# Two heads in one quadrant of 32 PSUM rows in a decoder layer's attention, with the output weights repacked during the state-space scan

**Trace summary.** The page is one execution under the profiler, slowest core; times in us unless marked ns, Lnnn a source line. Parts: engine busy times, 40 slices in busy tenths (PEclk is TensorE's granted clock), DMA queues, the critical chain, the costliest instruction groups (busy, mean ns, idle before and its releaser), DMA issues.

```text
span 183.8 us, 4333 instructions; the slowest of 8 cores (182.9 to 183.8 us)
## 1 busy us (share of the span) xinstructions
PE 166.8 (91%) x1623; PEld 118.6 (65%) x1623; DVE 133.9 (73%) x279; ACT 112.0 (61%) x263; POOL 58.5 (32%) x108
## 2 busy tenths in 40 slices
PE   7898998679799886999999899999898999999994
PEld 2445575346356454645677476877676998989994
DVE  3796649999999999974479994777037964366552
ACT  3579699999986544010489675859476537325220
POOL 6496091999466476621174000000000000000000
PEclk9999799999999999999999999999999999999999
DMA  3760889200000000023411100000000000000000
GB/s 83 176 211 0 202 289 321 113 0 0 0 4 0 0 0 0 4 42 49 38 31 22 36 1 5 4 1 4 6 0 4 0 3 4 4 2 16 4 0 14
DMA packets 5402, 7.77 MB, mean 42 GB/s; under 512 B 2443, under 2 KB 4997, under 8 KB 4997
## 3 DMA queue, kind: packets, MB, share of 16 engines
q1 hardware_dynamic: 4973, 7.30, 15.0%
q10 hardware_dynamic: 408, 0.20, 0.6%
HBM read 6.36 MB, written 0.13 MB: 35 GB/s over the span
## 4 chain that ended last, share of the span: by engine, by line
PE 53%; DVE 12%; issue 7%; ACT 3%; POOL 1%; DVEq 0%; POOLq 0%; ACTq 0%
PE ps L1868 8%; PE ps L1883 8%; PE ps L1601 4%; DVE hs L1102 4%; PE ps L1788 3%; PE ps L1777 3%; DVE wy L1122 3%; PE ps L1764 3%; PE ps L1794 2%; PE ps L1752 2%; DVE nm L1227 2%; PE ps L1814 2%; ACT hs L907 1%; PE ps L1839 1%; PE ps L1826 1%
## 5 line engine op out<-in xcount | busy, mean ns | idle before, releaser
L1102 DVE TENSOR_TENSOR_SCAN hs<-dA,ps 128x1024 f32<-128x1024 f32 x16 | 36.3, 2276 | 2.9 <-PE ps L1568 2.9
L787 ACT ACTIVATE dA<-dts,a_neg 128x255 f32<-128x255 f32 x64 | 27.2, 500 | 4.8 <-DVE hs L1102 4.3
L1478 PE MATMUL ps<-busy 128*128 128x512 bf16 x72 | 20.3, 407 | 1.2 <-DVE dA L1049 1.2
L1601 PE MATMUL ps<-wy,ident 128*128 128x512 f32 x42 | 20.2, 593 | 0.0
L1122 DVE TENSOR_TENSOR wy<-hs,ps 128x1024 f32<-128x1024 f32 x16 | 19.2, 1204 | 0.0
L589 POOL TENSOR_TENSOR hs<-uT,bt 128x512 f32<-128x512 f32 x16 | 16.5, 1040 | 6.0 <-DVE uT L1193 5.4
L1227 DVE TENSOR_REDUCE nm<-ps 128x1 f32<-128x384 f32 (+1 forms) x32 | 17.9, 613 | 0.5 <-PE ps L1765 0.4
L1568 PE MATMUL ps<-ident,hs 128*128 128x128 f32 x128 | 16.9, 273 | 0.5 <-POOL hs L589 0.5
L907 ACT ACTIVATE hs<-ps 128x768 f32<-128x768 f32 (+1 forms) x16 | 14.2, 917 | 4.2 <-PE ps L1780 4.0
L1883 PE MATMUL ps<-w,wy 128*128 128x128 f32 x128 | 15.9, 277 | 0.0
L1868 PE MATMUL ps<-late,w 128*128 128x128 f32 x128 | 15.6, 279 | 0.0
(11 more groups left out here) (266 smaller groups left out, 336.5 us busy)
## 6 DMA issues: line engine op xcount, KB each, us to landing
w<-in_w SPq DMA_DIRECT2D x2, 2048.0 KB
mats<-in_mats SPq DMA_DIRECT2D x1, 1028.0 KB, 8.0
k_stack<-parts_k SPq DMA_DIRECT2D x6, 64.0 KB
k_stack<-parts_k SPq DMA_DIRECT2D x9, 38.5 KB
x_tok<-in_x SPq DMA_DIRECT2D x2, 128.0 KB, 2.5
w_in<-in_w_in SPq DMA_DIRECT2D x2, 128.0 KB, 3.6
rows<-in_rows SPq DMA_DIRECT2D x1, 196.0 KB, 7.9
k_stack<-parts_k ACTq DMA_DIRECT2D x3, 64.0 KB
```

Source lines behind the costliest of these rows:

```text
L787: last = nc.scalar.activation(dA[:, order.index((c, p)) % DA_RING, d, n, 1:CH], dts[:, c, d, 1:CH], ACT.Exp, scale=a_neg[:, d, 2 * p + n:2 ...
L1102: scanned.by(nc.vector.tensor_tensor_scan(states, dA[:, k % DA_RING, :, :, :].rearrange("p d n t -> p (d n t)"), driven, 0.0, ALU.mult, AL ...
L1478: mm(ps[:, bank, :], busy[:, 0:P], busy[:, :], start=True, stop=True)
L1601: last = mm(two(ps[:, 5, :]), ident[:, :], wy[:, order.index((c, p)) % W_RING, :, n, :], start=(p == 0 and n == 0), stop=(p == PAIRS - 1 a ...
```

**Timings so far.**

| | before |
|---|---|
| median of the timed runs | 185.47 us |
| the profiled execution's own time | 185.57 us |
| its span on the slowest core | 183.8 us |
| PE / DVE / ACT / POOL busy | 166.8 / 133.9 / 112.0 / 58.5 us |
| chain that ended last: PE / DVE / issue / ACT | 53% / 12% / 7% / 3% |
| most of that chain: L1868 / L1883 (experts) / L1601 (sums of the scan) | 8% / 8% / 4% |
| granted TensorE clock, mean | 0.991 on the slowest core, 0.999 or 1.0 on the others |

**Computes.**

```python
x = x + mamba(layernorm(x), ...)                 # 4x512x128, inner width 256, 16 states
x = x + xattn(layernorm(x), ctx, ctx, ...)       # 16 heads of 8
x = x + experts(layernorm(x), ...)               # 8 experts, 128 -> 512 -> 128

def _mha(xq, xk, xv, Wq, bq, Wk, bk, Wv, bv, Wo, bo, causal):
    q, k, v = ...                                # einsum('bsd,hde->bhse') each
    w = softmax(q @ k / sqrt(8))                 # masked if causal
    out = einsum('bhqk,bhke->bhqe', w, v)
    return out.transpose(0, 2, 1, 3).reshape(..., 128) @ Wo + bo
```

**Patch.** The value tile of every second group of four heads is read through a window that begins 16 columns earlier, so that its values fall into rows 16 to 24 of a quadrant while those of the first group stay in rows 0 to 8. Both groups are summed into the same 128 columns. Everything behind it (copy, spreading of the sums, logarithm, exponential, normalising) has 128 columns where it had 256, and the output weights have two groups of 128 rows where they had four. TensorE brings the weights into that form in the scan stage, with an identity and a matrix that moves rows down by 16; ScalarE copies the result over the old weights. The number of products with the values stays. The PSUM banks of nearly all later products, and the order lists of all engines behind the scan, are other ones; `keep_busy` fillers are shorter or moved.

```diff
+SLOT = 16
+        wo_groups = [mat(f"wo{a}").rearrange("p (g e) -> p g e", g=G) for a in (1, 2)]
+        wo = [mat(f"wo{a}")[:, 0:2 * D].rearrange("p (w e) -> p w e", w=2) for a in (1, 2)]
+        window = lambda v, h: v.rearrange("p h x -> p (h x)")[:, 32 * h - SLOT * (h // GH % 2):32 * h - SLOT * (h // GH % 2) + 32]
...
+            one(pool.memset(slot_down[:, :], 0.0), "down0")
+            one(pool.affine_select(out=slot_down[:, :], in_=slot_down[:, :], compare_op=ALU.not_equal, fill=1.0,
+                                   base=SLOT, pattern=[[-1, P]], channel_multiplier=1), "down")
...
+                if s == (1, 2):
+                    act.wait_ge(packed_ps.sem, packed_ps.at("wo"))
+                    both = mats[:, MAT_AT["wo1"].start:MAT_AT["wo2"].stop].rearrange("p (a w e) -> p a w e", a=2, e=D)[:, :, 0:2, :]
+                    packed.by(nc.scalar.copy(both, ps[:, 7, :].rearrange("p (a w e) -> p a w e", a=2, w=2)), "wo")
...
-                logs[a].by(nc.scalar.activation(rsum[a][:, w, :], ps[:, sum_bank(a, i, w), 0:UNIT // GH * P], ACT.Ln), (i, w))
+                logs[a].by(nc.scalar.activation(rsum[a][:, w, 0:P], ps[:, sum_bank(a, i, w), 0:P], ACT.Ln), (i, w))
...
-                pv_sb[a].by(nc.vector.tensor_copy(ot[a][:, w, :], ps[:, pv_bank(a, i, w), 0:UNIT // GH * P]), (i, w))
+                pv_sb[a].by(nc.vector.tensor_copy(ot[a][:, w, 0:P], ps[:, pv_bank(a, i, w), 0:P]), (i, w))
...
+            def pack_wo():
+                pe.wait_ge(mats_in, 16)
+                pe.wait_ge(ut_sb[1].sem, ut_sb[1].at("ut"))
+                pe.wait_ge(consts.sem, consts.at("down"))
+                for a in range(2):
+                    for w in range(H // UNIT):
+                        to = ps[:, 7, tile(2 * a + w)]
+                        mm(to, ident[:, :], wo_groups[a][:, 2 * w, :], start=True, stop=False)
+                        last = mm(to, slot_down[:, :], wo_groups[a][:, 2 * w + 1, :], start=False, stop=True)
+                packed_ps.by(last, "wo")
...
                 if s == (1, 4):
+                    pe.wait_ge(packed.sem, packed.at("wo"))
                     keep_busy(3, 7)
...
                 if s == (1, 1):
                     project_out(0)
+                    pack_wo()
...
-                        last = mm(ps[32 * c:32 * c + 32, PV_BANK[i][g // 2], tile(g % 2)], v1a[:, j, h, :], pth[:, (H * i + h) % PT_RING, tile(j)],
-                                  start=(j == 0), stop=(j == key_tiles(i) - 1))
+                        last = mm(ps[32 * c:32 * c + 32, PV_BANK[i][g // 2], 0:P], window(v1a[:, j, :, :], h), pth[:, (H * i + h) % PT_RING, tile(j)],
+                                  start=(g % 2 == 0 and j == 0), stop=(g % 2 == 1 and j == key_tiles(i) - 1))
...
-                sum_ps[a].by(mm(ps[:, sum_bank(a, i, w), 0:UNIT // GH * P], sum_of[:, :, :].rearrange("p c m -> p (c m)"), ot[a][:, w, :],
+                sum_ps[a].by(mm(ps[:, sum_bank(a, i, w), 0:P], sum_of[:, :, :].rearrange("p c m -> p (c m)"), ot[a][:, w, 0:P],
...
-                for g in range(G):
-                    last = mm(ps[:, H_BANK[i], 0:P], wo[0][:, g, :], on[:, g, tile(i)], start=(g == 0), stop=(g == G - 1))
+                for w in range(H // UNIT):
+                    last = mm(ps[:, H_BANK[i], 0:P], wo[0][:, w, :], on[:, w, tile(i)], start=(w == 0), stop=(w == H // UNIT - 1))
...
-                for g in (2 * w, 2 * w + 1):
-                    last = mm(ps[:, O2_BANK[i], 0:D], on[:, g, tile(i)], wo[1][:, g, :], start=(g == 0), stop=(g == G - 1))
+                last = mm(ps[:, O2_BANK[i], 0:D], on[:, w, tile(i)], wo[1][:, w, :], start=(w == 0), stop=(w == H // UNIT - 1))
...
-            keep_busy(3, 7)
+            keep_busy(3, 0)
...
-            keep_busy(1, 4)
+            keep_busy(1, 1)
```

More of the change, by code:

```diff
@@ L132, in decoder_kernel @@
         select = sb("select", [PARTS * 2 * N, 2 * N], BF16)
-        sum_of = sb("sum_of", [P, GH, 32])
+        sum_of = sb("sum_of", [P, P // SLOT, SLOT])
+        slot_down = sb("slot_down", [P, P])
         diag_dp = sb("diag_dp", [P, DT, P])
@@ L235, in decoder_kernel @@
         BANK = 512
[L236 to L251, removed]
+        Q_BANK = ((7, 1, 6, 4), (1, 7, 1, 5))
+        K_BANK = ((0, 7, 0, 3), (7, 6, 0, 3))
+        MAX_BANK = ((2, 7, 0, 3, 6, 5, 2, 4, 0, 3, 5, 2, 1, 4, 7, 6), (2, 0, 1, 3, 7, 6, 0, 4, 5, 3, 4, 1, 7, 0, 1, 4))
+        NM_BANK = ((0, 3, 5, 2), (1, 6, 1, 3))
+        SCORE_BANK = ((4, 4, 4, 1, 4, 1, 4, 6), (5, 2, 5, 2, 6, 3, 1, 4))
+        PV_BANK = ((3, 2), (0, 3))
+        SUM_BANK = ((1, 2), (6, 3))
+        H_BANK = (4, 4)
+        Q2_BANK = (7, 4)
+        Q2_PICK_BANK = ((7, 2, 4, 1), (4, 0, 3, 1))
+        MAX2_BANK = ((7, 2, 4, 5, 2, 5), (4, 0, 3, 5, 1, 4))
+        NM2_BANK = (5, 2)
+        SCORE2_BANK = ((4, 0), (5, 5))
+        PV2_BANK = ((4, 0), (4, 5))
+        SUM2_BANK = ((3, 0), (4, 4))
+        O2_BANK = (0, 4)
         XN_BANK = (2, 5)
-        LOGIT_BANK = (2, 5)
-        GATE_BANK = (5, 6)
+        LOGIT_BANK = (2, 4)
+        GATE_BANK = (4, 2)
         B2_BANK = (4, 2)
-        UP_BANK = ((5, 3, 4, 5, 0, 4, 3, 0), (6, 1, 5, 2, 1, 6, 5, 1))
-        DOWN_BANK = ((2, 4, 6, 1, 5, 1, 5, 6), (2, 6, 2, 6, 5, 2, 5, 2))
+        UP_BANK = ((0, 3, 5, 0, 4, 3, 2, 0), (5, 0, 2, 5, 4, 2, 0, 4))
+        DOWN_BANK = ((4, 2, 4, 0, 5, 0, 5, 4), (5, 6, 2, 6, 0, 2, 0, 2))
         pv_bank = lambda a, i, w: (PV_BANK, PV2_BANK)[a][i][w]
@@ L295, in decoder_kernel @@
         consts = sig("consts", ["ident0", "ident", "select0"] + [f"select{j + 1}" for j in range(PARTS)] +
-                     ["mask0", "mask1", "masks", "maskk", "prefer", "sum0", "sum",
+                     ["mask0", "mask1", "masks", "maskk", "prefer", "sum0", "sum", "down0", "down",
                       "k2", "k2_ones", "ctx4", "k", "v1", "v1_one", "v2a", "v2b", "v2a_one"] + [f"v2b_one{c}" for c in range(GH)] +
@@ L348, in decoder_kernel @@
         v2_sb = sig("v2_sb", ["v2a"] + [f"v2b{c}" for c in range(GH)])
+        packed_ps = sig("packed_ps", ["wo"])
+        packed = sig("packed", ["wo"])
         proj_ps = sig("proj_ps", ["k0", "v0", "q", "k1", "v1", "k2", "v2"])
@@ L473, in send_max2 @@
                 sp.dma_start(q2_stack[NM_ROW:KEXP, :, tile(i)], nmT2[:, i, :]).then_inc(nm2_in[i], 16)
-            stack(sp, "k2", 2, 2, k2_stack[:, :, 0:SK])
[L476 to L483, removed]
+            stack(sp, "k2", 1, 0, k2_stack[:, :, 0:SK])
+            stack(sp, "k2", 1, 1, k2_stack[:, :, 0:SK])
+            stack(sp, "k2", 2, 0, k2_stack[:, :, 0:SK])
+            stack(sp, "k2", 2, 1, k2_stack[:, :, 0:SK])
+            send_max(0, 0)
+            send_max(0, 1)
+            stack(sp, "k2", 1, 2, k2_stack[:, :, 0:SK])
+            send_max(0, 2)
+            stack(sp, "k2", 2, 2, k2_stack[:, :, 0:SK])
             send_max(0, 3)
@@ L523, in _ @@
             one(pool.affine_select(out=sum_of[:, :, :], in_=sum_of[:, :, :], compare_op=ALU.not_equal, fill=1.0,
-                                   base=-HD, pattern=[[-32, GH], [0, 32]], channel_multiplier=1), "sum")
+                                   base=-HD, pattern=[[-SLOT, P // SLOT], [0, SLOT]], channel_multiplier=1), "sum")
+            one(pool.memset(slot_down[:, :], 0.0), "down0")
+            one(pool.affine_select(out=slot_down[:, :], in_=slot_down[:, :], compare_op=ALU.not_equal, fill=1.0,
+                                   base=SLOT, pattern=[[-1, P]], channel_multiplier=1), "down")
             words = lambda ap: ap.rearrange("p h t -> p (h t)").bitcast(FP32)
@@ L956, in _ @@
             to_stack("q", 0, 1)
+            to_stack("k1", 0, 1)
             to_stack("q", 0, 2)
@@ L959, in _ @@
             to_stack("q", 1, 0)
-            to_stack("k1", 0, 1)
             to_stack("q", 1, 1)
-            to_stack("q", 1, 2)
-            to_stack("q", 1, 3)
-            nm_copy(0, 0)
             to_stack("k1", 0, 2)
             to_stack("k1", 0, 3)
+            to_stack("q", 1, 2)
             to_stack("k1", 1, 0)
             to_stack("k1", 1, 1)
+            nm_copy(0, 0)
+            nm_copy(0, 1)
             to_stack("k1", 1, 2)
+            to_stack("q", 1, 3)
             to_stack("k1", 1, 3)
-            nm_copy(0, 1)
+            nm_copy(0, 2)
             exponentials(0, 0)
-            nm_copy(0, 2)
             exponentials(0, 1)
+            nm_copy(0, 3)
             exponentials(0, 2)
-            nm_copy(0, 3)
             exponentials(0, 3)
@@ L1035, in _ @@
             f_xnt_copy(1)
+            relu(8)
             logit_exp(1)
-            relu(8)
             relu(10)
+            relu(12)
             wt_copy(1)
-            relu(12)
             relu(14)
@@ L1245, in take_pv @@
                     dve.wait_ge(normed[a].sem, normed[a].at((i - 1, w)))
[L1246 removed]
+                pv_sb[a].by(nc.vector.tensor_copy(ot[a][:, w, 0:P], ps[:, pv_bank(a, i, w), 0:P]), (i, w))
             def normalise(a, i, w):
                 dve.wait_ge(inverse[a].sem, inverse[a].at((i, w)))
```

(307 more changed lines are left out.)

57 lines of the change are left out of this document (15 added, 42 removed).

**After the run.** New time over old: 0.9961, so close to no change.

| | before | after |
|---|---|---|
| median of 15 timed runs each | 185.71 us | 184.92 us |
| ratio, 95% interval | | 0.9961 [0.9951, 0.997] |
| profiled execution's own time | 185.57 us | 184.90 us |
| its span on the slowest core | 183.8 us | 183.0 us |

The account below looks back on a forecast made before the run. The prediction took VectorE to bound the scan and TensorE everything behind it. It summed 185.5 - 3.5 (work removed) - 0.3 (copies) + 0.5 (packing) + 0.7 (other waits) = 182.9 us, between 180.6 and 185.2 us.

Parts of the forecast that it names:

- What bounds each stage: Scan stage: VectorE bound, busy 9.90 of 10 us; behind it TensorE, busy for all of 10 us in the experts' stage.
- The work removed: Behind the scan: TensorE saves 0.45 us twice and 0.22 us four times in output projections, 0.22 us eight times in spreadings; 3.5 us.
- waits that would end last instead: Stretches where VectorE reduces the scores: the new orders may let another wait end last, losing 0.7 us of the gain.
- The copies: Inversion of the sums: VectorE's copy or product falls from 0.42 to about 0.28 us, ScalarE's 0.39 by less; 0.3 us saved.
- The packing: One scan step: sixteen added instructions take about 1.8 us of TensorE, idle some 1.6 us in ten; VectorE delayed 0.5 us.
- no buffer: Scan stage: the filler before the packing was not counted as room to absorb its TensorE work.
- The way to the slower side: Scan and behind: full 1.8 us delay, TensorE waiting for exponentials, removed work only filling gaps; 186.5 us, chance of slower 0.11.

**Why the forecast gain was only partly there.**

The forecast was a gain of 2.6 us, to 182.9 us; measured were 0.7 us, to 184.92 us. The main cause: the packing of the output weights on the chip costs 1.8 to 1.9 us where it was put, in a step of the scan in which the next products for VectorE stand right behind it, and it was counted with 0.5 us. With the weights packed by the host the changed kernel takes 183.11 us, 0.9856 of the kernel before, instead of 0.9961. With the same packing done by the chip in the place of ten filler products one step earlier it takes 183.29 us, 0.9865. The trace puts the delay in the scan stage at 1.6 us. That is 1.4 of the 1.9 us that are missing; 0.4 us more are missing in the work removed.

**What bounds each stage: right for the scan and the experts, in the main for the attentions.** The forecast had the scan bound by VectorE and all behind it by TensorE. Taking work from TensorE there paid: the smaller sizes alone, in the old order and with the weights packed by the host, took the kernel from 185.91 to 183.07 us.

**The work removed: right in kind, too large in sum.** The forecast counted 3.5 us of TensorE and 0.3 us of copies, 3.8 us, and took off 0.7 us for waits that would end last instead, which leaves 3.1 us. The sizes alone brought 2.7 us (1.46% of 185.9): 1.1 us are lost where 0.7 us were expected. The experts' stage held what was counted for it: two spreadings and two projection groups at 0.22 us, 0.88 us, against 0.87 us in the traces. The attentions were counted with some 2.9 us and gave 1.64 us. The single products shrank as counted there too: in the chain the first projection of one tile fell from 0.95 to 0.50 us, and a spreading whose result is waited for from 0.63 to 0.42 us. But not all of them stood where TensorE was the limit. From the scores of the second attention to its products with the values it is 2.21 us with and without the smaller sizes, as the chain goes through ScalarE's exponentials (1.25 us) once the spreading is short. From there to the experts some 1.6 us were counted and 0.79 us came (9.49 to 8.70 us): the chain goes through the inversion of the sums on ScalarE and VectorE (1.11 us), and a projection and a spreading run beside it. The forecast put this loss on VectorE's reduction of the scores and on the new orders; the traces show it at ScalarE's work, in the old orders already.

**The copies: right in size.** The forecast had ScalarE fall by less than VectorE and counted 0.3 us for both. At half the columns ScalarE's logarithm went from 386 to 277 ns and VectorE's copy from 424 to 290 ns, and the inversion where it stands last in the chain before the experts went from 1.37 to 1.11 us. The reason given, that ScalarE's cost is mostly fixed, is not borne out: halving the columns took off 109 ns, so at 256 columns some 218 of the 386 ns go by the columns, an estimate from the two measured times. The Trainium skill, in "ScalarE: Activation LUTs" (Step-by-step: what each stage is for), gives 0.833 ns for each element of a lane, which makes an estimate of 107 ns for 128 columns; the trace agrees with 109 ns.

**The packing: the step that failed.** The forecast had it as 1.8 us of TensorE work that delays VectorE by 0.5 us. The work was sized rightly, sixteen instructions in 1.79 us of the chain (65.87 to 67.66 us). The delay was taken from an average, TensorE idle for 1.6 us in a stretch of ten, and not from the step in which the packing stands. In that step the kernel before had its driving terms (the products that feed a later scan) ready 0.35 us before VectorE added the carried states to them. Of 1.79 us only 0.35 us had room, and the rest, 1.44 us, became a wait; the trace shows 1.38 us of idle VectorE and everything behind it 1.56 us later. The idle time of TensorE was in the other steps, the filler one step earlier among it. The forecast even set that filler aside as no buffer; its place was free. The Trainium skill, in "PSUM — Partial Sum Buffer" (Engine vs sequencer instructions), says that the matrix products of TensorE start and complete in program order. The trace agrees: the products that spread C (the factor of VectorE's product behind the scan) and the driving terms began right behind the packing, at 67.50 and 67.72 us; in the kernel before, without the packing ahead of them, they began at 65.72 and 65.94 us.

**The way to the slower side: its first half is what happened.** The forecast named a course to 186.5 us: the packing delays the driving terms by its full 1.8 us, the new orders leave TensorE waiting for ScalarE's exponentials, and the removed work had only filled gaps. The delay came, 1.6 us. The waits for exponentials grew a little, from 0.5 us before to 1.2 us after the change in the attentions, and cost nothing that shows: with the new sizes and no packing the attentions take 54.26 us in the new orders and 54.16 us in the old ones. That the removed work only filled gaps holds for the smaller part of it: the sizes alone brought 2.7 of the 3.8 us counted.

**The new orders by themselves: nothing, at the new sizes.** The forecast tied its loss of 0.7 us to them. With the new sizes and no packing, the new orders give 183.11 us and the old ones 183.07 us. With the old sizes the new orders lose 1.0 us (186.90 against 185.91 us). So they neither made the gain nor took it; that the sizes and the orders interact this way was not foreseen. What makes the difference stays open. The longest new wait of TensorE in the slower combination, 0.6 us ahead of the scores of the second attention, stands with 0.5 us in the changed kernel too.

With the measured terms the sum closes: 2.7 us of smaller sizes and 0.0 of orders, less 1.9 us of packing, is 0.8 us; measured were 0.7 us. In the forecast the work removed was 1.1 us too large before its deduction, and the 0.7 us taken off for another cause made up for most of that. This was luck in part: another wait does end last, but not the one that was named.

**What to carry to other kernels.**

Work added to an engine that is idle on the average is priced by the gap at its own place in the queue: find the next thing behind it that another engine waits for, and take the time between its end and its use. Here that was 0.35 us for a work of 1.8 us. If a filler of that length stands nearby, try the work in its place: here that brought the kernel to 183.29 us, against 183.11 us with no packing on the chip at all.

When a change comes with new orders, run the sizes and the orders apart: an order costs one thing at one set of durations and another at the next.

**What was not expected of the hardware.**

Nothing in the engines' rates. The delay of a single step in a pipeline of scans kept its full size to the end of the stage: 1.58 us at 68.97 us, 1.56 us at 88.99 us, so the fillers and waits behind it gave nothing back. An fp32 product of 128 columns whose result is waited for shows in the chain with 0.43 us a pair, and with 0.22 us where another product follows at once:

```profile
137.29 0.43 PE ps L1821 x2
...
159.55 0.22 PE ps L1821 x2
```

At 256 columns, in the kernel before, the same two cases stand with 0.63 us and, at 137.47 us, with 0.45 us:

```profile
158.17 0.63 PE ps L1794 x2
```

So halving the columns saves 0.2 us of such a product either way, and the 0.2 us more that it takes where its result is waited for stay.
